# Graph network kernel: the last span of each edge phase written out, five of its tiles summed in four steps and its products made ahead of the last edges, and an early GpSimd addition

**Profiler page.** How to read it: one execution, slowest core, us unless ns; L and a number is a source line. 1 busy time by engine, 2 the same in 40 slices (tenths; PEclk the granted TensorE clock), 3 DMA queues, 4 the chain that set the end, 5 groups by cost and what they waited for, 6 DMA issues and landing times. The chain is left out here.

```text
span 5922.1 us, 67918 instructions
## 1 busy us (share of the span) xinstructions
PE 4348.6 (73%) x18086; PEld 2498.5 (42%) x18087; DVE 3708.6 (63%) x4215; ACT 1960.2 (33%) x3451; POOL 3029.2 (51%) x3084
## 2 busy tenths in 40 slices
PE   5988878997037777886677777767777777777776
PEld 3444434543012222444444444444454444444444
DVE  7988773045999999335555556555555565555556
ACT  0112220023258888223333332333333233333333
POOL 5777772010000000027777774677777737777772
PEclk9999999997579999998988988889888888888888
DMA  2355568974331111568888783778888748888882
GB/s 78 112 155 177 182 188 283 306 266 165 117 140 55 64 54 44 191 217 252 253 249 255 246 252 114 224 248 254 249 250 254 215 130 252 250 252 251 249 249 74
DMA packets 747896, 1157.58 MB, mean 195 GB/s; under 512 B 83434, under 2 KB 589854, under 8 KB 740484
## 3 DMA queue, kind: packets, MB, share of 16 engines
q1 hardware_dynamic: 635988, 896.11, 45.4%
q0 software_dynamic: 111792, 260.11, 16.5%
HBM read 750.04 MB, written 405.88 MB: 195 GB/s over the span
## 5 line engine op out<-in xcount | busy, mean ns | idle before, releaser
L1633 POOL DMA_INDIRECT gathered<-P,src_cols x2352 | 2228.2, 947 | 716.2 <-issue 690.0
L1755 DVE TENSOR_TENSOR_SCAN running<-pen_rows,running,ps 128x512 f32<-128x512 bf16 x1170 | 1433.5, 1266 | 1316.2 <-PE ps L1681 1293.1
L1807 ACT COPY run_rows<-ps 128x512 f32<-128x512 f32 x1176 | 631.0, 588 | 2050.8 <-PE ps L1644 2050.8
L1674 PE MATMUL ps<-span_counts,powers 128*128 128x448 f32 x2100 | 1016.6, 612 | 37.0 <-ACT powers L1787 17.8
L1681 PE MATMUL ps<-ident,gathered 128*128 128x128 f32 x2352 | 432.4, 313 | 770.2 <-DMA gathered<-P,src_cols 768.9
L1175 PE MATMUL ps<-gat_share,gat_message 128*32 128x400 f32 x1600 | 557.5, 502 | 382.7 <-ACT gat_message L1112 382.7
L1681 PEld LDWEIGHTS ps<-ident,gathered 128*128 128x128 f32 x2352 | 304.0, 158 | 1140.3 <-DMA gathered<-P,src_cols 910.7
L1644 PE MATMUL ps<-ident,running 128*128 128x128 f32 x4704 | 747.3, 312 | 25.1 <-DVE running L1755 24.6
L319 POOL DMA_INDIRECT blocks_fetched<-unit_rows,step_block_index x496 | 637.0, 1284 | 210.5 <-issue 131.0
L1644 PEld LDWEIGHTS ps<-ident,running 128*128 128x128 f32 x4704 | 649.0, 163 | 37.2 <-issue 25.9
L1674 PEld LDWEIGHTS ps<-span_counts,powers 128*128 128x128 f32 x2100 | 423.2, 224 | 301.8 <-issue 260.7
(11 more groups left out here) (307 smaller groups left out, 4838.1 us busy)
## 6 DMA issues: line engine op xcount, KB each, us to landing
extremes<-run_rows SPq DMA_DIRECT2D x588, 512.0 KB, 4.8
pen_rows<-pens SPq DMA_DIRECT2D x294, 512.0 KB
span_counts<-C SPq DMA_DIRECT2D x525, 224.0 KB, 4.6
ring<-A_blocks SPq DMA_DIRECT2D x112, 800.0 KB, 4.8
C<-stage_c SPq DMA_DIRECT2D x25, 1600.0 KB, 7.7
A_blocks<-stage_a SPq DMA_DIRECT2D x25, 1600.0 KB
ring<-C SPq DMA_DIRECT2D x25, 1600.0 KB, 8.0
ring<-C SPq DMA_DIRECT2D x25, 1562.5 KB, 6.5
```

The lines of the kernel that those rows point to most:

```text
L1633: pool.indirect_dma_start(out=got[:, step % GU, q, :], out_offset=None, in_=st["P"], in_offset=bass.IndirectOffsetOnAxis(ap=st["src_cols"] ...
L1674: last = pe.matmul(ps[:, SUM + i, 0:SPAN], powers[:, u % 2, i, :], counts[:, u, :], start=start, stop=isinstance(turn, int) and turn == TU ...
L1755: last = dve.tensor_tensor_scan(run[:, u % 2, i, :], pen[:, half, i, u % 2 * EI:(u % 2 + 1) * EI], ps[:, IN + u % 2, :], start, ALU.add, op)
L1807: act.copy(rows[:, u, :, i, :], ps[:, BACK + 2 * (u % 2) + i, :].rearrange("p (q f) -> p q f", f=FEAT)).then_inc(s_rows.sem, 1)
```

**Timings so far.**

| | us |
|---|---|
| median of 3 runs | 5922.69 (5921.78 to 5930.43) |
| the profiled execution's own time | 5924.07 |
| span of the profile | 5922.1 |
| TensorE matmuls busy in the span | 4348.6 |
| VectorE busy | 3708.6 |
| GpSimd busy | 3029.2 |
| ScalarE busy | 1960.2 |
| the 2352 gathers of the edge phases, busy on GpSimd (mean 947 ns) | 2228.2 |

**Reference program.**

```python
msg = concatenate([h[src], h[dst]], axis=-1) @ Mw.T + Mb
s1 = segment_sum(msg, dst); s2 = segment_sum(msg * msg, dst)
mx = segment_max(msg, dst); mn = segment_min(msg, dst)
mean = s1 / deg; var = relu(s2 / deg - mean * mean); std = sqrt(var + 1e-30)
agg = concatenate([mx, mn, std, var], axis=-1)
h_neigh = concatenate([agg, agg * (logd / 4), agg * (4 / logd)], axis=-1)
u = concatenate([h, h_neigh], axis=-1) @ Uw.T + Ub
...  # batch norm over the nodes, mixing product, leaky relu, residual, layer norm, elu
```

**Patch.** The last of the seven spans is written out instead of being a pass of the loop. In it five tiles are summed in four steps, so that its 25 tiles are summed in its first 20 steps. The eight steps that are left read the sums (step 20), make the products of the span before (21 and 22), the variance (22), the standard deviation (23), and then the products of the last span itself and their additions (24 and 25), all ahead of the last scan. The code that made these products in the next phase is gone from there. Apart from that, GpSimd adds a one-column tile to itself once when the first inner layer is entered, before its wait for P; the same kind of addition stands already in the next phase, ahead of each group of gathers.

```diff
@@ -1542,6 +1542,12 @@
     @block.gpsimd
     def _(pool):
 
+        if par.layer == 0:
+            warmed = signal(nc, st, "g_warmed")
+            pool.memset(buf["idle"][:, :], 0.0).then_inc(warmed.sem, 1)
+            pool.wait_ge(warmed.sem, 1)
+            pool.tensor_tensor(buf["idle"][:, :], buf["idle"][:, :], buf["idle"][:, :], ALU.add).then_inc(warmed.sem, 1)
+            pool.wait_ge(warmed.sem, 2)
         pool.wait_ge(stored.sem, stored.at(16 * NG))
         pool.memset(buf["update"][:, SPAN * SPANS:NP], 0.0).then_inc(signal(nc, st, "g_padded").sem, 1)
     made.passed(3 * NG)
@@ -1609,18 +1615,41 @@
                 turn(t)
             turn(TURNS - 1)
         span(0)
-        with eng.Fori(1, SPANS) as s:
+        with eng.Fori(1, SPANS - 1) as s:
             span(s)
-
-    def has_sum(turn, u):
-        return not (isinstance(turn, int) and turn == TURNS - 1 and u > 0)
+        for t in range(TURNS):
+            for u in range(GU):
+                body(SPANS - 1, t, u, (SPANS - 1) * (TURNS * GU) + t * GU + u)
+
+
+
+
+    LAST_SUM = 4 * NT // 5 - 1
+
+    def is_last(span):
+        return isinstance(span, int) and span == SPANS - 1
+
+    def tiles_of(span, turn, u):
+
+        if is_last(span):
+            i = turn * GU + u
+            lo, hi = ((5 * x + 3) // 4 for x in (i, i + 1))
+            return [(n, n % GU, n == 0, n == NT - 1) for n in range(lo, min(hi, NT))]
+        if isinstance(turn, int) and turn == TURNS - 1 and u > 0:
+            return []
+        return [(turn * GU + u, u, isinstance(turn, int) and turn == 0 and u == 0, isinstance(turn, int) and turn == TURNS - 1)]
+
+    def behind_sums(span, turn, u):
+
+        if is_last(span):
+            return max(turn * GU + u - LAST_SUM, 0)
+        return u if isinstance(turn, int) and turn == TURNS - 1 else 0
 
     def over_span(buf, span):
         return buf[:, bass.ds(span * SPAN, SPAN)]
 
-    def slot_loads(span, turn, u):
-
-        return span * (TURNS if u == 0 else TURNS - 1) + turn + 1
+    def slot_loads(span, turn, n, slot):
+        return span * (TURNS if slot == 0 else TURNS - 1) + (n // GU if isinstance(n, int) else turn) + 1
 
     @block.gpsimd
     def _(pool):
@@ -1662,17 +1691,14 @@
             products(SUM, ((par.weight(2), over_span(par.h, span)), (par.weight(5), std[:, :]), (par.weight(6), var[:, :]), (both[:, 0, :], q)))
 
         def work(span, turn, u, step):
-            if has_sum(turn, u):
-                n = span * NT + turn * GU + u
-                pe.wait_ge(s_cnt[u].sem, s_cnt[u].at(slot_loads(span, turn, u) * 16))
-                pe.wait_ge(s_pow.sem, s_pow.at(n + 1))
-                start = isinstance(turn, int) and turn == 0 and u == 0
+            for n, slot, start, stop in tiles_of(span, turn, u):
+                pe.wait_ge(s_cnt[slot].sem, s_cnt[slot].at(slot_loads(span, turn, n, slot) * 16))
+                pe.wait_ge(s_pow.sem, s_pow.at(span * NT + n + 1))
                 if start and not first(span):
 
                     pe.wait_ge(s_span.sem, s_span.at(TAKEN * (span - 1) + 3))
                 for i in range(2):
-                    last = pe.matmul(ps[:, SUM + i, 0:SPAN], powers[:, u % 2, i, :], counts[:, u, :], start=start,
-                                     stop=isinstance(turn, int) and turn == TURNS - 1)
+                    last = pe.matmul(ps[:, SUM + i, 0:SPAN], powers[:, slot % 2, i, :], counts[:, slot, :], start=start, stop=stop)
                 last.then_inc(s_sum.sem, 1)
             pe.wait_ge(s_got[u].sem, s_got[u].at((span * TURNS + turn + 1) * 16 * TILES_IN))
             if not early(step, 2):
@@ -1682,24 +1708,24 @@
             last.then_inc(s_turn.sem, 1)
             if not early(step, 1):
                 turn_back(step - 1, (u - 1) % 2)
-            if not has_sum(turn, u) and not first(span):
-                if u == 2:
+            behind = behind_sums(span, turn, u)
+            if not first(span):
+                if behind == 2:
                     pe.wait_ge(s_span.sem, s_span.at(TAKEN * span - 1))
                     scaled_products(span - 1)
-                elif u == 3:
+                elif behind == 3:
                     pe.wait_ge(s_span.sem, s_span.at(TAKEN * span))
                     plain_products(span - 1)
+                elif behind == 5:
+                    scaled_products(span)
+                elif behind == 6:
+                    pe.wait_ge(s_span.sem, s_span.at(TAKEN * SPANS - 3))
+                    plain_products(span)
         pe.wait_ge(entered_act.sem, entered_act.at(0))
         pe.wait_ge(entered_dve.sem, entered_dve.at(0))
         pe.wait_ge(s_both.sem, s_both.at(3))
         steps(pe, work)
         turn_back(GSTEPS - 1, 1)
-
-        def last_products():
-            scaled_products(SPANS - 1)
-            pe.wait_ge(s_span.sem, s_span.at(TAKEN * SPANS - 3))
-            plain_products(SPANS - 1)
-        tail["products"] = last_products
 
     @block.vector
     def _(dve):
@@ -1755,41 +1781,42 @@
                 last = dve.tensor_tensor_scan(run[:, u % 2, i, :], pen[:, half, i, u % 2 * EI:(u % 2 + 1) * EI],
                                               ps[:, IN + u % 2, :], start, ALU.add, op)
             last.then_inc(s_scan.sem, 1)
-            if not has_sum(turn, u):
-                if u == 1:
-                    read_sums(span)
-                elif u == 2:
-                    if not first(span):
-                        take_scaled(span - 1, TAKEN * span - 1)
-                else:
-                    if not first(span):
-                        take_plain(span - 1, TAKEN * span - 1)
-                    variance(span)
+            behind = behind_sums(span, turn, u)
+            if behind == 1:
+                read_sums(span)
+            elif behind == 2:
+                if not first(span):
+                    take_scaled(span - 1, TAKEN * span - 1)
+            elif behind == 3:
+                if not first(span):
+                    take_plain(span - 1, TAKEN * span - 1)
+                variance(span)
+            elif behind == 5:
+                take_scaled(span, TAKEN * SPANS - 4)
+            elif behind == 6:
+                take_plain(span, TAKEN * SPANS - 4)
         steps(dve, scan)
-
-        def last_update():
-            take_scaled(SPANS - 1, TAKEN * SPANS - 4)
-            take_plain(SPANS - 1, TAKEN * SPANS - 4)
-        tail["update"] = last_update
 
     @block.scalar
     def _(act):
         def work(span, turn, u, step):
-            if has_sum(turn, u):
-                n = span * NT + turn * GU + u
+            for t, slot, start, stop in tiles_of(span, turn, u):
+                n = span * NT + t
                 if not early(n, 2):
                     act.wait_ge(s_sum.sem, s_sum.at(n - 1))
 
-                    if isinstance(turn, int) and turn == 0 and u == 0:
+                    if start:
                         act.wait_ge(s_sum.sem, s_sum.at(n))
-                tile_of_p = dyn_tile(pn, turn * GU + u)
-                act.copy(powers[:, u % 2, 0, :], tile_of_p)
-                act.activation(powers[:, u % 2, 1, :], tile_of_p, ACT.Square).then_inc(s_pow.sem, 1)
+                tile_of_p = dyn_tile(pn, t)
+                act.copy(powers[:, slot % 2, 0, :], tile_of_p)
+                act.activation(powers[:, slot % 2, 1, :], tile_of_p, ACT.Square).then_inc(s_pow.sem, 1)
             if not early(step, 2):
 
                 rows_out(step - 2, (u - 2) % GU, span * TURNS + turn + (0 if u >= 2 else -1))
             if isinstance(turn, int) and turn == 0 and u == 2 and not first(span):
                 deviation(span - 1)
+            if behind_sums(span, turn, u) == 4:
+                deviation(span)
 
         def deviation(span):
             act.wait_ge(s_span.sem, s_span.at(TAKEN * span + 8))
@@ -1808,7 +1835,6 @@
         steps(act, work)
         for u in (GU - 2, GU - 1):
             rows_out(GSTEPS - GU + u, u, GSTEPS // GU - 1)
-        deviation(SPANS - 1)
 
     @block.sync
     def _(sp):
@@ -1819,14 +1845,14 @@
 
         def work(span, turn, u, step):
 
-            if has_sum(turn, u):
-                if isinstance(turn, int) and turn == 0:
+            for n, slot, start, stop in tiles_of(span, turn, u):
+                if isinstance(n, int) and n < GU:
                     if not first(span):
 
-                        sp.wait_ge(s_sum.sem, s_sum.at(span * NT if u == 0 else span * NT - GU + u))
+                        sp.wait_ge(s_sum.sem, s_sum.at(span * NT if slot == 0 else span * NT - GU + slot))
                 else:
-                    sp.wait_ge(s_sum.sem, s_sum.at(span * NT + turn * GU + u - GU + 1))
-                sp.dma_start(counts[:, u, :], st["C"][bass.ds(turn * GU + u, 1), :, bass.ds(span * SPAN, SPAN)].rearrange("a p n -> p (a n)")).then_inc(s_cnt[u].sem, 16)
+                    sp.wait_ge(s_sum.sem, s_sum.at(span * NT + n - GU + 1))
```

(3 more changed lines are left out.)

**Predicted.** GpSimd's gathers were taken to pace the edge phase and TensorE's turn of group 1, behind the products, to set the end. Savings 15.0 + 2 x 9.6 = 34.2, less some 6, left 28: 5894 us, range 5885 to 5906.

**After the run.** The edit hardly moved the run time (-0.42%).

The changed kernel took 5903.14 us (median of 5 runs, 5895.06 to 5906.79). The kernel before, run beside it, took 5928.27 (median of 5, 5921.78 to 5931.61). The ratio is 0.9958 with a 95% interval of 0.9944 to 0.9973, a gain of about 25 us. The profiled span went from 5922.1 to 5899.3, which is 22.8 less.

What follows compares the result with a forecast made beforehand.

Steps and rivals of the forecast that it cites:

- the products gate the turn of group 1: End of edge phase, TensorE: last span's products stand before group 1's turn; without them it starts near 5805.0, not 5814.64 (third layer).
- the edge phase would carry them: Edge phase: paced by GpSimd's gathers, so slack of the other engines was expected to hold the moved products, variance and standard deviation.
- the feared stall of GpSimd: Edge phase: denser last span lags beyond the four gather buffers, GpSimd stalls over 12 us a layer, time about 5935.
- The saving of 9.6: Third layer, second taken alike: group 1's turn starts about 2.0 us after its gathers' issue ends, saving about 9.6 us.
- The saving of 15.0: First layer: with the idle 9.03 us also gone, group 1's turn starts near 3615.4 instead of 3630.37, saving 15.0 us.
- The price of the lower clock: First multiplications after the edge phase: TensorE arrives less busy, at the lower clock, costing about 2 us a layer, some 6 in all.
- The sum: Whole kernel: savings 15.0 + 2 x 9.6 = 34.2 us, less some 6 for the clock, leaving 28.
- The 9.03 us ahead of the first GpSimd addition: First layer, GpSimd: 9.03 us idle without releaser, read as first-use cost that the early addition moves to an existing wait.

**Why the prediction came close, and which of its steps missed.**

**The main cause** of the gain, 25 us (ratio 0.9958, interval 0.9944 to 0.9973), is that the last span's products, with the variance and standard deviation ahead of them, no longer stand between the turns of group 0 and group 1 at the end of each edge phase. The time from the end of the last edge gather's issue to the turn of group 1 fell from 27.99, 24.28 and 23.23 us in the three layers to 16.42, 15.14 and 14.44, together by 29.5. Three further kernels show the parts, run beside the kernel before, which took 5920.85 us there. The early addition alone took 4.81 us from that time in the first layer. With the whole change and only the products put back between the two turns, it was 14.65 us longer in the three layers together than with the whole change, and the kernel took 5912.28 us. The whole change without the addition took 5904.64 us. What the early sums and deviation bring, as the difference between the addition alone (70.07 us in the three layers) and the products put back (60.65), is 9.4.

**That the products gate the turn of group 1** was right, and so was the expectation that the edge phase would carry them. With the last span as changed and the addition left out, the edge phases took 981.35, 980.81 and 981.42 us, against 982.07, 980.59 and 981.24 before, and in no trace is there a gap of more than 0.32 us between two gathers of an edge phase. So the feared stall of GpSimd behind the denser last span did not come.

**The saving of 9.6** that was put down for the second and for the third layer measured 9.14 and 8.79. It had the turn of group 1 start 2.0 us after the end of its gathers' issue, 13.6 after the last edge gather; the turn came at 15.14 and 14.44. In the second layer the landing of these gathers does open the turn, but 4.05 us after the end of their issue; that the saving is near all the same is luck, as this layer had needed 24.28 us before and not the 23.23 of the third, on which the estimate was made. In the third layer VectorE's maxima and minima of group 0, behind the last scan, open the turn, 3.45 us after the end of the gathers' issue.

**The saving of 15.0** for the first layer measured 11.57. This is the step that missed most: it took GpSimd's gathers for the only gate once the 9.03 us ahead of the first addition were gone, and so had the turn of group 1 come 13.0 us after the last edge gather. The issue of these gathers ended at 11.23, nearly as forecast (11.0). But the last scan ends only 11.40 us after the last edge gather there, and turning it back, turning group 0 and taking its maxima follow, so the turn of group 1 comes at 16.42. The products themselves hold that scan: cut to 8 of 448 columns, they let it end at 8.37 and the turn come at 13.45. Leaving them out of the last steps does not free the scans altogether: with the products put back between the turns, the last turn of gathered rows waited for its own gathers in every layer, until 5.18, 5.45 and 6.22 us after the end of their issue.

**The price of the lower clock**, put at 6 in all for the first multiplications, was not paid there. The prediction had TensorE come to them at the lower clock. With the whole change the products and the last turns stand ahead of them, the granted clock was 1.00 in the 11 us after the first layer's turn of group 1, and the first twelve multiplications took 5.32 us. A smaller price was paid earlier: the last scan's turning back took 1.97 us and the turn of group 0 1.59 to 1.66, where the same work takes 1.04 elsewhere, about 1.5 a layer that is contained in the 16.42, 15.14 and 14.44. The price on the multiplications exists too: with the products on 8 columns the granted clock was 0.75 before and 0.85 after the turn of group 1, the twelve took 6.15 us, and the stretch from that turn to the next layer (in the third, to the end) grew by 2.1, 2.6 and 2.0 us in the three layers. That kernel took 5903.09 us in one run, 17.8 less than the kernel before beside it, so that its shorter wait for the turn of group 1 brought no gain beyond the 25 of the whole change. So here the products in the last steps cost the scans up to 3 us and give it back by keeping TensorE at full clock. The Trainium skill ("TensorE: Matmul & The Clock Gate", "What's actually happening") says that the clock is set by how busy TensorE has been recently, at 1.2 or 2.4 GHz; the matmuls of these traces, 1.94 against 1.06 for the same turn, agree.

**The sum** thus came out near for two reasons that cancel: savings put at 34.2 and measured at 29.5, and a give-back of 6 that did not come. The change of 28.7 that was forecast (5894 from 5922.69) was measured as 25.1; the larger part of the distance from 5894 to 5903.14 is that the kernel before, run beside it, took 5928.27. In the profiled execution 6.6 of the 29.5 are hidden by a start 1.07 later and edge phases 5.55 longer. An edge gather took 949 ns in the mean in that execution and 947 in the kernel before and in the one without the addition. The edges of the kernel without the addition, which has the same last span, do not show this (981.35, 980.81 and 981.42 us), so it is not laid to the change; what makes gathers differ by that much between executions stays open.

**The 9.03 us ahead of the first GpSimd addition** were rightly read as a cost of first use: with the early addition that wait is 6.81 at the early place, hidden by the wait for P, and 0.17 at the old one; without it the wait is 8.98 again at the old place. The Trainium skill ("GPSIMD Engine Reference", "Instruction dispatch") tells of a load of about 6 us, with no visible instruction, at the first call of freshly loaded code. The wait with no releaser here is of that kind; its size agrees at the early place (6.81), while at the old place (9.03) it is half as long again as that load, and no run shows what fills it.

**What to carry to other kernels.**

When work is taken off the path at the end of a phase, list every chain that meets at the next gate, the last scan with its turn-backs as well as the transfers, and time each from the same event: the second latest of them bounds the saving. Put such work where the engine that does it waits anyway; on TensorE it then also held the clock for what followed here (first twelve multiplications 5.32 us, against 6.15 with narrow products). A wait of several us with no releaser ahead of an engine's first instruction of a kind, as of GpSimd's first addition here, may be moved by issuing one such instruction early, in a wait that is longer.

**What the runs showed of the hardware beyond what was expected.**

- Moving matmuls ahead of a gate kept the next ones fast: the granted clock after the gate was 1.00 with the full products and 0.85 with the products cut to 8 of 448 columns, and of the 3.0 us by which the first layer's turn of group 1 came earlier (13.45 for 16.42 us) 2.1 were given back behind it.
- The last gathers of an edge phase opened their turn 6.2 us after the end of their issue, in the third layer with the products put back, where the gathers of group 0 in the first layer of the kernel before had taken 2.0. Those of group 1 in the second layer of the changed kernel took 4.05.
- A first addition on GpSimd came after 6.66 to 6.81 us of idle time with no releaser in the early place and after 8.98 to 9.03 in the late one; the first addition of the second and third layers of the changed kernel came after 0.17.
